# A fused attention and mixture-of-experts block: attention operands built a batch ahead, a new group order on TensorE, small pieces moved between VectorE, GpSimd and ScalarE

**Profiler page.** One profiled execution on the slowest core, in us unless ns is written; L12 is line 12 of the kernel. 1 busy time (PEld: TensorE's weight loads), 2 busy tenths in 40 slices (PEclk: granted clock), 3 DMA queues, 4 the chain that ended last, 5 costly groups with the idle time before them and its releaser, 6 DMA issues.

```text
span 273.7 us, 8792 instructions
## 1 busy us (share of the span) xinstructions
PE 241.3 (88%) x2772; PEld 174.5 (64%) x2776; DVE 226.6 (83%) x751; ACT 157.1 (57%) x303; POOL 129.6 (47%) x228
## 2 busy tenths in 40 slices
PE   8497988888899889989696889999999999999994
PEld 3244555555555555645454537888979897989892
DVE  4668899899999899999978789979797887979642
ACT  1133766676676677758676636465555465646552
POOL 1736436552653545354756712535453444445351
PEclk9889999999999999999869999999999999999999
DMA  7990000000000000000000000000000000000000
GB/s 218 269 225 2 5 2 4 2 1 2 0 0 0 0 0 0 0 0 0 2 0 4 2 0 1 4 1 19 2 22 0 19 0 19 0 19 19 0 22 19
DMA packets 12562, 6.20 MB, mean 23 GB/s; under 512 B 4521, under 2 KB 12284, under 8 KB 12540
## 3 DMA queue, kind: packets, MB, share of 16 engines
q1 hardware_dynamic: 12246, 5.48, 8.2%
q10 hardware_dynamic: 294, 0.44, 0.5%
HBM read 4.87 MB, written 1.05 MB: 22 GB/s over the span
## 4 chain that ended last, share of the span: by engine, by line
DVE 49%; PE 25%; issue 15%; POOL 3%; DVEq 3%; ACT 2%; DMA 1%; POOLq 0%; SPq 0%; ACTq 0%
DVE negmax L552 12%; DVE negmax L559 4%; PE bank_av L1272 4%; DVE q2T L548 3%; DVE u L879 3%; DVE qcat L774 2%; PE bank_t L1043 2%; DVE choice L714 2%; PE bank_av L1155 2%; DVE qcat L763 2%; PE bank_t L1250 2%; DVE choice L726 2%; PE bank_t L1069 2%; PE bank_s L1030 1%; DMA cs<-ctx_in 1%
## 5 line engine op out<-in xcount | busy, mean ns | idle before, releaser
L914 ACT ACTIVATE prob<-bank_st 128x768 f32<-128x768 f32 x64 | 52.4, 818 | 42.1 <-PE bank_st L1085 42.1
L483 POOL TENSOR_TENSOR hid<-u,spreadc 128x256 f32<-128x256 f32 x64 | 47.1, 740 | 60.6 <-DVE u L879 45.3
L552 DVE TENSOR_REDUCE negmax<-bank_s 128x6 f32<-128x768 f32 x64 | 60.7, 948 | 7.1 <-PE bank_s L1059 6.3
L1272 PE MATMUL bank_av<-hid,w 128*128 128x256 f32 x144 | 45.0, 395 | 0.8 <-POOL hid L483 0.2
L995 ACT ACTIVATE s<-bank_t,bcol 128x256 f32<-128x256 f32 x48 | 22.8, 475 | 31.8 <-PE bank_t L1252 31.8
L908 ACT COPY qkT<-bank_t 128x1024 bf16<-128x1024 bf16 x32 | 32.2, 1007 | 9.4 <-PE bank_t L1043 9.2
L879 DVE SCALAR_TENSOR_TENSOR u<-bank_t,bcol,s 128x256 f32<-128x256 f32 x48 | 23.1, 481 | 14.3 <-ACT s L995 14.1
L1250 PE MATMUL bank_t<-xTh,w13h 128*128 (+1 forms) x96 | 34.2, 356 | 0.3 <-ACT spreadc L1009 0.2
L1252 PE MATMUL bank_t<-xTh,w13l 128*128 (+1 forms) x96 | 27.1, 282 | 0.0
L1251 PE MATMUL bank_t<-xTl,w13h 128*128 (+1 forms) x96 | 26.9, 281 | 0.0
L1069 PE MATMUL bank_t<-identb,qcat 128*128 128x128 bf16 x128 | 13.0, 226 | 14.4 <-DVE qcat L774 14.0
(11 more groups left out here) (154 smaller groups left out, 653.0 us busy)
## 6 DMA issues: line engine op xcount, KB each, us to landing
w<-We_in SPq DMA_DIRECT2D x3, 512.0 KB, 5.5
y_out<-outb SPq DMA_DIRECT2D x8, 128.0 KB, 1.8
xs<-x_in SPq DMA_DIRECT2D x1, 896.0 KB, 7.2
cs<-ctx_in SPq DMA_DIRECT2D x1, 896.0 KB, 9.7
spreadf<-spread_in SPq DMA_DIRECT2D x1, 512.0 KB
maskf<-masks_in ACTq DMA_DIRECT2D x1, 320.0 KB, 4.0
w<-ws_in SPq DMA_DIRECT2D x3, 64.0 KB, 4.1
xs<-x_in SPq DMA_DIRECT2D x1, 128.0 KB, 2.9
```

What stands on the lines that cost most here:

```text
L483: g.tensor_tensor(hid[:, slot, :], u[:, slot, :], spreadc[:, slot, :], ALU.mult).then_inc(hid_done, 1)
L552: v.tensor_reduce(negmax[:, j % 2, 2 * a:2 * a + 2, :], bank_s[:, :, 0:3 * P].rearrange("p h (n s) -> p h n s", s=P), AX_X, ALU.max, negat ...
L914: s.activation(prob[:, j % 2, 2 * a:2 * a + 2, :], bank_st[:, :, 0:3 * P], ACT.Exp).then_inc(exp_done, 1)
L1272: last = mm(ps_y, w2[:, k, :], hid[:, k % SLOTS, :], start=k == 0, stop=k == RCH, skip_group_check=True)
```

**Timings so far.**

- measured, median of three: 275.2 us
- profiled execution: 275.54 us, its span 273.7 us
- busy: PE, DVE, ACT, POOL: 241.3, 226.6, 157.1, 129.6 us
- 60 to 92 us (attention), of 32 us: PE, DVE, ACT, POOL: 28.26, 29.84, 21.96, 15.77 us
- granted clock, 28 to 124 us: 1.00
- granted clock, 124 to 140 us: 0.84
- first maximum starts: 15.30 us
- copy of q2T of the last unit starts: 146.95 us
- copy of q2T in the first unit of two successive batches starts: 64.08 and 79.76 us
- first product of an expert's hidden layer is consumed (`u`): 167.75 us

**Computes.**

```
x = x + tanh(g_xattn) * attention(layernorm(x), ctx, ctx)     # 16 heads of 8, causal, alibi bias
x = x + tanh(g_ffn)   * ffn(layernorm(x))

scores = q k^T / sqrt(8) + m_h * (s - t),  -inf where s > t;  out = softmax(scores) v
ffn: p = softmax(x gate_w^T); two of four groups by their top-2 sums of p + gate_b, then two of 16 experts;
     y = sum over the chosen e of p_e * ((silu(x We1_e + be1_e) * (x We3_e + be3_e)) We2_e + be2_e)
     z = (silu(x ws1 + bs1) * (x ws3 + bs3)) ws2 + bs2;   y + z
```

**Modification.**

- `qcat`, `kcat` and `vcat` have a whole batch per buffer and two buffers by parity of the batch; the pieces are built for a whole batch at once, one or two batches ahead. `kin` is gone: GpSimd reads `cs` itself.
- The shift pieces (two small operations per unit) are GpSimd's, except in batch 0. Two units' outputs share one bank: reciprocal and division are made once for two units on VectorE, and the addition to `xs` is GpSimd's (`residual`). The values' copy is ScalarE's.
- TensorE makes `second` after the second half's transposed scores, no longer ahead of the first half's.
- On VectorE, work of the batch and the division stand between the two maxima; merging and the copy of `q2T` stand after the second.
- The low parts of the weights are VectorE's, in six pieces in batches 3 to 5, no longer GpSimd's in two operations in and after the last batch; other setup moves too. GpSimd's second layer norm has its place within the last batch.
- Attention's hardware loop becomes straight code. The experts are as before.

```diff
         def batches(eng, body):
+            for b in range(B + 1):
+                body(b, b % 2)
+
+        def repeated(eng, body):
             body(0)
...
+            def parts(b, v, rest, cat, places, step, built, half):
...
+                n = 3 * b
+                if half == 0:
+                    copy(high, v).then_inc(step, 1)
+                    pool.wait_ge(step, n + 1)
+                    g.tensor_tensor(rest[:, :, :], v, rows[:, :, high[0], :], ALU.subtract).then_inc(step, 1)
+                else:
+                    pool.wait_ge(step, n + 2).then_inc(pool_passed, 1)
+                    copy(middle, rest[:, :, :]).then_inc(step, 1)
+                    pool.wait_ge(step, n + 3)
+                    g.tensor_tensor(rows[:, :, low, :], rest[:, :, :], rows[:, :, middle[0], :],
+                                    ALU.subtract).then_inc(built, 1)
...
+            def shift(b, j):
+                n, odd = UPB * b + j, b % 2
+                both = negmax[:, j % 2, :, 0:TPB].rearrange("p h n -> p n h")
+                row_hi, row_lo = [qcat[:, odd, :, HPU * j:HPU * (j + 1), R_MAX + part] for part in range(2)]
+                pool.wait_ge(merge_done, n + 1)
+                g.tensor_scalar(row_hi, both, 1.0, 1.0, ALU.mult, ALU.mult).then_inc(chi_done, 1)
+                pool.wait_ge(chi_done, n + 1)
+                g.tensor_tensor(row_lo, both, row_hi, ALU.subtract).then_inc(c_ready, 1)
...
+            def residual(b, pair):
+                m = 2 * b + pair
+                pool.wait_ge(o_read, m + 1)
+                columns = slice(pair * 2 * HPU * DH, (pair + 1) * 2 * HPU * DH)
+                rows = xs[:, tiles(b), columns].rearrange("p n (u c) -> p u n c", u=2)
+                g.tensor_tensor(rows, onorm[:, pair, :, :].rearrange("p (u n) c -> p u n c", u=2), rows,
+                                ALU.add).then_inc(x1_ready, 1)
...
-            def body(b):
+            def body(b, odd):                                   # GpSimd
                 for j in range(UPB):
...
+                    sb, sj = back(b, j, 1, UPB)
+                    if sb > 0:
+                        shift(sb, sj)
+                    if j == 0 and 0 < b < B - 1:
+                        build_k(b + 1, 1 - odd, 1)
+                    if j in (1, 2) and exists(b + 1):
+                        build_q(b + 1, 1 - odd, j - 1)
+                    if j == 3 and exists(b + 2):
+                        build_k(b + 2, odd, 0)
+                        power(b + 2)
+                    if j % 2 == 1 and exists(b - 1):
+                        residual(b - 1, j // 2)
+                    if b == B - 1 and j > 0:
+                        power2(j - 1)
+                        normalise(j - 1)
...
-            def body(b):
+            def body(b, odd):                                   # VectorE
                 for j in range(UPB):
...
                     if exists(b):
                         maximum(b, j, 0)
-                    if j == 1 and exists(b + 1):
-                        variance(b + 1)
+                    if j == 0 and exists(b + 1):
+                        make_qhat(b + 1)
+                    if j == 2 and exists(b + 2):
+                        tile_stats(b + 2, 0)
+                        tile_stats(b + 2, 1)
+                        merge_stats(b + 2)
+                        variance(b + 2)
+                    if exists(ob) and oj % 2:
+                        dve.wait_ge(ot_done, UPB * ob + oj + 1)
+                        v.reciprocal(rsum[:, :, :], o[:, :, :, DH]).then_inc(recip_done, 1)
+                        dve.wait_ge(recip_done, m + 1)
+                        wait(dve, x1_ready, m - 1)
...
+                        v.scalar_tensor_tensor(onorm[:, oj // 2, :, :].rearrange("p n (h d) -> p (n h) d", d=DH),
+                                               o[:, :, :, 0:DH].rearrange("p n h d -> p (n h) d"), tg[:, 0:1],
+                                               rsum[:, :, :].rearrange("p n h -> p (n h)").unsqueeze(2).to_broadcast(
+                                                   [P, 2 * TPB * HPU, DH]), ALU.mult, ALU.mult).then_inc(o_read, 1)
+                    if b == B - 1:
+                        tile_stats_2(j)
+                    if exists(b):
+                        maximum(b, j, 1)
+                        merge_maxima(b, j)
                     if exists(pb):
                         second_q(pb, pj)
...
+                    if b == 1:
+                        padding(j)
+                    if 3 <= b < 6 and j % 2:
+                        low_weights(2 * (b - 3) + j // 2)
...
             def body(b, odd):                                   # TensorE
...
                     if exists(b):
                         scores(b, j, 0)
-                    if exists(pb):
-                        second(pb, pj)
                     if exists(eb):
                         scores_t(eb, ej, 0)
...
                     if exists(b):
                         scores(b, j, 1)
...
                     if exists(eb):
                         scores_t(eb, ej, 1)
+                    if exists(pb):
+                        second(pb, pj, odd if j > 0 else 1 - odd)
                     if exists(ab):
...
+                        values(ab, aj, odd if j == UPB - 1 else 1 - odd)
```

More of the change, by code:

```diff
@@ L43 @@
 HPU = H // UPB
-HALVES = 2
-HPH = H // HALVES
 QUAD = 32
@@ L150, in program @@
         rstd = sb("rstd", [P, TPB])
[L151 to L157, removed]
+        qhat = sb("qhat", [P, TPB, D])
+        qrest = sb("qrest", [P, TPB * H, DH])
+        krest = sb("krest", [P, TPB * H, DH])
+        qcat = sb("qcat", [P, 2, TPB, H, ROWS], BF16)
+        kcat = sb("kcat", [P, 2, TPB, H, ROWS], BF16)
+        vcat = sb("vcat", [P, 2, TPB, H, QUAD])
         qkT = sb("qkT", [P, UPB, 2, 2 * SEQ], BF16)
@@ L383, in copy @@
                     return g.tensor_scalar(at(*where), value.unsqueeze(2).to_broadcast(
[L384 to L406, removed]
+                        [P, TPB * H, where[2], DH]), 1.0, 1.0, ALU.mult, ALU.mult)
+                n = 3 * b
[9 more added lines that the diff above has]
+                                    ALU.subtract).then_inc(built, 1)
@@ new lines, in tiles, with build_q @@
+            def tiles(b):
+                return bass.ds(TPB * b, TPB)
+            def build_q(b, odd, half):
+                if half == 0:
+                    if b > 1:
+                        pool.wait_ge(t2_done, UPB * (b - 1)).then_inc(pool_passed, 1)
+                    pool.wait_ge(qhat_ready, b + 1).then_inc(pool_passed, 1)
+                parts(b, qhat[:, :, :].rearrange("p n (h d) -> p (n h) d", d=DH), qrest, qcat[:, odd, :, :, :],
+                      ((0, 1, 3), (3, 1, 2), 5), q_step, q_built, half)
@@ new lines, in build_k @@
+            def build_k(b, odd, half):
+                if half == 0:
+                    if b > 1:
+                        pool.wait_ge(t_done, UPB * (b - 1)).then_inc(pool_passed, 1)
+                    if b == 1:
+                        pool.wait_ge(cr_in, 16)
+                parts(b, cs[:, tiles(b), :].rearrange("p n (h d) -> p (n h) d", d=DH), krest, kcat[:, odd, :, :, :],
+                      ((1, 2, 3), (2, 2, 2), 0), k_step, k_built, half)
+            def shift(b, j):
[6 more added lines that the diff above has]
+                g.tensor_tensor(row_lo, both, row_hi, ALU.subtract).then_inc(c_ready, 1)
@@ L411, in power @@
                 g.tensor_tensor(rstd[:, :], var8[:, :], minus_half[:, 0:TPB], ALU.pow).then_inc(rstd_ready, 1)
+            def residual(b, pair):
[5 more added lines that the diff above has]
+                                ALU.add).then_inc(x1_ready, 1)
             pool.wait_ge(half_set, 1)
-            build_k(0, 0)
             power(0)
[L416 to L422, removed]
+            pool.wait_ge(c0_in, 16)
+            pool.wait_ge(krows_set, 1)
+            build_k(0, 0, 0)
+            build_k(0, 0, 1)
+            first_v()
+            power(1)
+            build_k(1, 1, 0)
+            build_k(1, 1, 1)
             def low_biases():
@@ L448, in normalise @@
                     pool.wait_ge(xh_ready, b + 1)
-            def body(b):
+            def body(b, odd):
                 for j in range(UPB):
[L452 to L455, removed]
-                    if j == 1 and exists(b + 1):
[L457 to L466, removed]
+                    sb, sj = back(b, j, 1, UPB)
[13 more added lines that the diff above has]
+                        normalise(j - 1)
+            for b in range(B):
+                body(b, b % 2)
+            shift(B - 1, UPB - 1)
+            for group in range(3, len(STAT_GROUPS) - 1):
                 power2(group)
                 normalise(group)
-                if group in (0, 2):
-                    low_weights(group // 2)
+                if group in (3, 4):
+                    residual(B - 1, group - 3)
             low_biases()
@@ L530, in make_qhat, with build_q0 @@
```

(136 more changed lines are left out.)

89 lines of the change are left out of this document (32 added, 57 removed).

**Forecast.** VectorE, with TensorE close behind, was taken to bound attention. Its 32 units at 3.5 us give 112 us, 19.7 us less; with 1.5 us lost after it, 275.2 - 18.2 = 257 us, range 250 to 266.

**After the run.** The kernel now needs 4.5% less time.

The changed kernel takes 263.07 us (261.75 to 263.39) where the kernel before takes 275.31 us: a ratio of 0.9547 (95% interval 0.9513 to 0.9581), 12.2 us less. The profiled spans are 261.4 and 273.7 us.

| stretch of the span | before | after | difference |
|---|---|---|---|
| start to the first maximum | 15.30 | 13.40 | -1.9 |
| first maximum to the last copy of q2T (32 units of attention) | 131.65 | 115.48 | -16.2 |
| last copy of q2T to the first `u` of the experts (tail) | 20.80 | 26.13 | +5.3 |
| first `u` to the end (experts) | 105.95 | 106.39 | +0.4 |

The account below looks back on a forecast made before the run.

Parts of the forecast that it names:

- VectorE sets the pace and the moved pieces free it: Attention's steady batches: VectorE is busy 29.84 of 32 us; relieving it takes a unit from 3.92 to 3.5 us, 19.7 us less.
- 1.0 us comes off VectorE in each unit: Attention, per unit: shift pieces 0.19 and 0.28 us, addition 0.29 us, copies and halved divisions another 0.3 us leave VectorE.
- The estimate of 0.3 us for copies and divisions: Attention, per unit: copies and halved divisions were estimated to take another 0.3 us off VectorE.
- The second transpose stands where its input is ready: Attention, TensorE's order: the second transpose moves to where its input has long been ready; no separate size given.
- The holds in the last batch go: Last batch of attention: GpSimd's subtraction, beside which a merge took 2.38 us, leaves; about 4 us back for two calls.
- GpSimd's longer operations might hold VectorE's merge: Attention, strongest opposing case: merge and shift held, TensorE waits in each unit; 4.2 us a unit, 279 us; slower given 0.04.
- The start stays as it is: Stretch before the first maximum at 15.30 us: change left near zero.
- The second layer norm changes by about nothing, and the last pair's output on GpSimd costs 1.5 us: After attention: second layer norm left near zero, 1.5 us lost where the last pair's output passes GpSimd.

**Why the prediction was right in direction and its gain too large.**

The prediction put the time at 257 us; it is 263.07 us. The main cause of the measured 12.2 us is attention: its 32 units take 115.48 us instead of 131.65, 16.2 us less, because VectorE, which sets the pace, is busy 12.96 us in a steady batch instead of 14.80, and because TensorE no longer waits for the shift ahead of the second transpose (3.1 us in eight waits from 60 to 92 us before, none after). Put back alone, the first part costs 9.6 us and the second 17.6. Of the 16.2 us and a shorter start (1.9 us) two thirds reach the end, because the stretch between attention and experts (the tail) grows from 20.80 to 26.13 us. Operands built a batch ahead, one division for two units, and straight code were not tried apart.

A run in which one thing of the changed kernel is altered is compared with the changed kernel as it comes out on the same chip: 264.2 us for the runs of 273.83, 281.81 and 260.13 us, 263.3 us for that of 256.48 us.

- *VectorE sets the pace and the moved pieces free it.* Right. The prediction put a unit at 3.5 us and 32 of them at 112 us; a steady unit takes 3.52 us. All 32 take 3.61 us each, because the first and last units are slower, so 16.2 us came where 19.7 were forecast. With the shift pieces (the high and low part of each maximum) alone put back on VectorE the kernel took 273.83 us, 9.6 us more: VectorE was busy 15.13 us in a batch, and the batch took 16.05 us instead of 14.09.
- *1.0 us comes off VectorE in each unit.* Too large as a sum: its busy time fell by 0.46 us a unit (14.80 to 12.96 us in a batch). The low parts of the weights put 0.27 us a unit back in these batches (two pieces of 0.55 us in a batch), and the durations of small operations can't be added up: in the kernel before, seven of them with 1.63 us in all overlap and fill 1.16 us, from 81.67 to 82.83 us. The estimate of 0.3 us for copies and divisions comes out by mean durations (0.23 us a unit for two copies, 0.12 for reciprocal and division). The prediction left VectorE 3.1 us a unit, where it was busy 3.24, and took 0.4 us off the unit, which is what came (3.92 to 3.52 us).
- *The second transpose stands where its input is ready.* Right, and needed: with its old place alone put back the kernel took 281.81 us, 17.6 us more. There it stood behind the shift pieces on GpSimd, which are complete 0.65 us after the merge, where VectorE's were after 0.45 us, so a part of the loss comes from that move. The two undoings cost 27.2 us together, more than twice the gain, so neither owns a share. The new place without the lighter VectorE, in the kernel before, made it 287.02 us where that kernel took 275.77, 11.3 us slower: the copy of q2T then stands behind the shift pieces, and TensorE waits for it in each unit.
- *The holds in the last batch go.* Right: in the kernel before, the merge of the maxima took 2.38 and 1.60 us beside GpSimd's two subtractions of 2.6 us. Over the last four units (copy of q2T to copy of q2T) that kernel took 19.6 us (127.32 to 146.95), 3.9 us more than a steady batch; after, 13.9 us (114.94 to 128.88), about as much as a steady one. The 3.9 us are not the two holds alone, as the forecast of about 4 us had it: during the first TensorE waited 2.32 us for the shift, and its clock then stood at 0.50 from 136 to 140 us. How much each was worth was not tried apart. The second hold, and the row of that stretch:

```profile
143.36 2.63 POOL L421 TENSOR_TENSOR w13l<-w,w13h 128x1152 fp32r<-128x1152 f32 x1
144.40 1.60 DVE L559 TENSOR_TENSOR negmax<-negmax 128x4 f32<-128x4 f32 x1
```

```profile
136.00:140.00 4.00, 4.00 (x44) 2.62 (x46) 2.68 (x7) 2.38 (x3) 1.93 (x3) 0.50 0.00 0
```

- *GpSimd's longer operations might hold VectorE's merge.* This did not happen in steady units. In the stretch from 60 to 92 us every merge took 0.17 us, where the kernel before had 0.17 or 0.34. GpSimd is then waiting for just this merge (23.6 us in 22 waits, from 40 to 120 us). Once, in the last batch, a merge took 0.62 us beside a GpSimd operation of 0.61 us. The Trainium skill, page "SBUF — State Buffer", section "Who interferes with whom", says that a `tensor_tensor` with both inputs in SBUF contends with GpSimd's reads; the 2.38 us merge under GpSimd's 2.62 us subtraction agrees.
- *The start stays as it is.* Missed by 1.9 us, to the good: the first maximum starts at 13.40 us, not 15.30. In the kernel before, TensorE's first transposes waited 3.9 us for GpSimd's pieces of q; after, VectorE writes those of batch 0, and the wait is 1.1 us.
- *The second layer norm changes by about nothing, and the last pair's output on GpSimd costs 1.5 us.* This step failed, and it is by a little the largest error: the tail grew by 5.3 us. The 1.5 us is an allowance for passing GpSimd (the addition itself takes 0.45 us there) and leaves out what stands behind it in that engine's order. The addition for the first half of the last batch is ahead of the normalisation of batches 4 and 5, and that for the second half ahead of batch 6. GpSimd stood idle for 2.9 and 4.6 us there, the last 1.1 us of the first wait and the whole second one with variances ready (131.4 and 133.8 us), and TensorE without tokens. With both additions put behind the normalisation of those batches, and nothing else moved, the kernel took 256.48 us, 6.8 us less, and the tail 19.35 us. That this is close to the forecast of 257 us is in part luck: in that run attention still takes 116.0 us instead of 112, and a tail 3.0 us shorter than forecast and a start 2.1 us shorter make up for it.
- *TensorE's clock was not in the sum.* It fell to half after TensorE had waited 1.37 and 1.00 us for tokens: 0.60 from 136 to 140 us and 0.50 to 148 us. With idle products (nobody reads their result) put in the waits and nothing moved, it stayed at 1.00 and the kernel took 260.13 us, 4.1 us less. The page "TensorE: Matmul & The Clock Gate" of the Trainium skill, section "Part 1: The HAM clock gate (the "warmup" mystery)", says that the clock follows how busy TensorE has been recently; these two runs, 0.50 with the waits and 1.00 with them filled, agree.

The two large errors go the same way: 3.5 us less gain in attention and 3.8 us more loss in the tail, with 0.4 us more in the experts. The start, 1.9 us better than forecast, offsets a part, which is luck. Together they are 5.9 us on the profiled spans; the forecast was off by 6.1 us.

**What to carry to other kernels.**

When work is moved to another engine, look at what it stands ahead of in that engine's order, above all at the end of a stage: two operations of 0.45 us that wait for late data held back work of earlier batches, the second by 4.6 us, and cost 6.8 us in all. In a software pipeline an engine's order and another engine's load are one change: here each of two parts undone alone cost most of the gain or more than it, and one of them alone made the old kernel slower. Where TensorE waits between two dense stages, look at the granted clock behind the waits: here 2.37 us of waits were followed by half speed, and filling them gave back 4.1 us.

**What the runs showed of the hardware.**

- Two short waits of TensorE (1.37 and 1.00 us for tokens) were followed by more than 10 us at half clock (rows of 4 us with 0.60, 0.50 and 0.50; 2.4 GHz is 1.00), in which it waited again, for 2.10 us; that cost 3.8 us, more than the two waits themselves.
- Longer GpSimd operations did not slow small VectorE ones whose result GpSimd was waiting for (0.17 us), but VectorE's `qhat` beside them took 0.52 us on average (60 to 92 us) instead of 0.34, and the merge in the last batch once 0.62 us.
- With attention as straight code instead of a hardware loop the instruction packets of one queue were 20 instead of 12, and steady batches were still the shorter ones. What the loop itself had cost was not tried apart; in the kernel before, whose loop body is two batches, their lengths went 15.68, 16.12, 15.68 us (64.08 to 111.56 us), and after, two in a row took 14.09 us.
